# The last expert in two token halves, with the four engine orders drawn anew

## The edit

For expert 15 alone, G, U, RG, RU, GL, MN, AC, D and AD take a part: 0 for tokens 0 to 255, 1 for tokens 256 to 511. Part 1 uses the other bank of the gate, the up and the down products. Every `up` now also waits for the low weights, as `gate` did. The order lists of TensorE, ScalarE, VectorE and GpSimd are new from front to end; shown are the attention's start and the stretches from expert 0 on where the changed code acts.

```diff
 TENSOR_ORDER
-idle.0.2 idle.0.7 idle.0.3 xt.B q.B xt.A r.B k q.A r.A idle.0.6 v K.0 idle.0.2 pr.B.0 pr.B.1 K.1 M.0.0 M.0.1 M.0.2 pr.B.2
+idle.0.2 idle.0.7 idle.0.3 xt.B q.B xt.A r.B k q.A r.A v idle.0.6 K.0 idle.0.2 pr.B.0 pr.B.1 K.1 M.0.0 M.0.1 M.0.2 pr.B.2
...
-rT.3 rT.2 U.5 bi.2 bi.3 G.5 D.0 D.1 D.2 U.6 U.7 G.6 G.7 U.8 U.9 D.3 D.4 G.8 G.9 D.5 U.10 U.11 G.10 D.6 D.7 G.11 U.12 U.13 D.8
-G.12 G.13 D.9 U.14 G.14 D.10 D.11 D.12 U.15 G.15 D.13 D.14 D.15
+rT.3 G.4 bi.2 bi.3 G.5 D.0 D.1 D.2 U.6 U.7 G.6 G.7 U.8 D.3 U.9 G.8 D.4 D.5 G.9 U.10 U.11 G.10 G.11 D.6 D.7 D.8 U.12 U.13 G.12
+D.9 G.13 D.10 U.14 D.11 G.14 D.12 U.15.0 G.15.0 D.13 G.15.1 U.15.1 D.14 D.15.0 D.15.1
 SCALAR_ORDER
-RU.9 GL.6 GL.7 RG.8 RG.9 GL.8 GL.9 RU.10 RU.11 RG.10 GL.10 RG.11 RU.12 RU.13 GL.11 RG.12 RG.13 GL.12 GL.13 RU.14 RG.14 GL.14
-RU.15 RG.15 GL.15
+GL.6 GL.7 RU.8 RU.9 RG.8 RG.9 GL.8 GL.9 RG.10 RU.10 RU.11 RG.11 GL.10 GL.11 RU.12 RU.13 RG.12 GL.12 RG.13 GL.13 RU.14 RG.14
+GL.14 RG.15.0 RU.15.0 GL.15.0 RG.15.1 RU.15.1 GL.15.1
 VECTOR_ORDER
-x2n.2 lg.0 cs.0 x1.3 rt.0 x2n.3 lg.1 lg.2 cs.1 x2l.3 cs.2 rt.1 lg.3 bi.0 cs.3 rt.2 lo.5 rt.3 bi.1 AC.0 bi.2 bi.3 AC.1 AC.2
-AC.3 AD.0 AD.1 lo.6 lo.7 AC.4 AC.5 AD.2 AD.3 AD.4 AC.6 AD.5 AC.7 AC.8 AC.9 AD.6 AD.7 AC.10 AD.8 AC.11 AD.9 AC.12 AC.13 AD.10
-AD.11 AC.14 AD.12 AD.13 AC.15 AD.14 AD.15
+x2n.2 lg.0 cs.0 x1.3 rt.0 x2n.3 lg.1 lg.2 cs.1 x2l.3 lo.5 lg.3 rt.1 cs.2 cs.3 rt.2 rt.3 bi.0 bi.1 lo.6 AC.0 bi.2 bi.3 AC.1
+AC.2 AC.3 AD.0 AD.1 AD.2 AC.4 AC.5 AD.3 lo.7 AD.4 AD.5 AC.6 AC.7 AC.8 AC.9 AD.6 AD.7 AC.10 AC.11 AD.8 AD.9 AC.12 AD.10 AC.13
+AD.11 AD.12 AC.14 AD.13 AC.15.0 AD.14 AC.15.1 AD.15.0 AD.15.1
 POOL_ORDER
-rs.2 x2l.2 rs.3 MN.0 MN.1 MN.2 MN.3 MN.4 MN.5 MN.6 MN.7 MN.8 MN.9 MN.10 MN.11 MN.12 MN.13 MN.14 MN.15
+rs.2 x2l.2 rs.3 MN.0 MN.1 MN.2 MN.3 MN.4 MN.5 MN.6 MN.7 MN.8 MN.9 MN.10 MN.11 MN.12 MN.13 MN.14 MN.15.0 MN.15.1
...
+LAST_PARTS = 2
+def bank_of(e, part):
+    return e + part if e == E - 1 else e
+def columns_of(e, part):
+    if e == E - 1:
+        return slice(S // LAST_PARTS * part, S // LAST_PARTS * (part + 1))
+    return TOKENS[part]
 def turns(e, part=None):
+    if e == E - 1:
+        return len(PARTS) + e - SPLIT + 1 + part
...
 def last_of_bank(e, part):
+    if e == E - 1:
+        return turns(e - 2 + part)
...
             def up(e, part=None):
+                pe.wait_ge(low_w, e // 2 + 1)
                 await_inputs(e, part)
...
-                first_products(e, 1, ps_s[:, 2 + e % 2, :], TOKENS[part]).then_inc(up_mm, 1)
+                first_products(e, 1, ps_s[:, 2 + bank_of(e, part) % 2, :], columns_of(e, part)).then_inc(up_mm, 1)
-            def down_product(e):
-                pe.wait_ge(act_done, e + 1)
+            def down_product(e, part=None):
+                pe.wait_ge(act_done, e + 1 + (part or 0))
...
-                    pe.wait_ge(acc_done, e - RING + 1)
-                for i in range(NT):
-                    last = pe.first(mm(down_bank[e % 4][:, cols(i)], acts[:, e % RING, cols(i)], dn_s[:, e, :], start=True, stop=True))
+                    pe.wait_ge(acc_done, bank_of(e, part) - RING + 1)
+                for i in range(NT) if part is None else HALF_TILES["AB"[part]]:
+                    last = pe.first(mm(down_bank[bank_of(e, part) % 4][:, cols(i)], acts[:, e % RING, cols(i)], dn_s[:, e, :], start=True, stop=True))
...
-            def gated(e):
-                dve.wait_ge(glu_done, e + 1)
-                dve.wait_ge(clip_done, e + 1)
+            def gated(e, part=None):
+                dve.wait_ge(glu_done, e + 1 + (part or 0))
+                dve.wait_ge(clip_done, e + 1 + (part or 0))
+                at = columns_of(e, part)
```

More of the change, by code:

```diff
@@ L63 @@
 TENSOR_ORDER = """
-idle.0.2 idle.0.7 idle.0.3 xt.B q.B xt.A r.B k q.A r.A idle.0.6 v K.0 idle.0.2 pr.B.0 pr.B.1 K.1 M.0.0 M.0.1 M.0.2 pr.B.2
-pr.B.3 M.0.3 pr.B.4 pr.B.5 M.0.4 M.0.5 pr.B.6 pr.B.7 pr.A.0 M.0.6 pr.A.1 M.0.7 pr.A.2 pr.A.3 M.1.0 M.1.1 pr.A.4 M.1.2 pr.A.5
-T.0 M.1.3 pr.A.6 M.1.4 pr.A.7 M.1.5 M.1.6 idle.0.1 S.0.3.0 S.0.3.1 M.1.7 M.2.0 S.0.0.0 S.0.0.1 M.2.1 S.0.1.0 M.2.2 S.0.1.1
-M.2.3 T.1 S.0.2.0 M.2.4 S.0.2.1 M.2.5 gr.0 M.2.6 M.2.7 S.1.3.0 S.1.3.1 M.3.0 gr.1 M.3.1 M.3.2 S.1.0.0 S.1.0.1 M.3.3 M.3.4 gr.2
@@ L68 @@
[L68 to L72, removed]
@@ L73 @@
-U.2.1 rT.0 G.2.1 idle.4.2 G.3.1 U.3.1 U.0.2 lg.3 G.0.2 U.1.2 bi.0 rT.1 U.2.2 G.1.2 bi.1 G.2.2 idle.4.4 U.3.2 U.4 G.3.2 G.4
-rT.3 rT.2 U.5 bi.2 bi.3 G.5 D.0 D.1 D.2 U.6 U.7 G.6 G.7 U.8 U.9 D.3 D.4 G.8 G.9 D.5 U.10 U.11 G.10 D.6 D.7 G.11 U.12 U.13 D.8
-G.12 G.13 D.9 U.14 G.14 D.10 D.11 D.12 U.15 G.15 D.13 D.14 D.15
+idle.0.2 idle.0.7 idle.0.3 xt.B q.B xt.A r.B k q.A r.A v idle.0.6 K.0 idle.0.2 pr.B.0 pr.B.1 K.1 M.0.0 M.0.1 M.0.2 pr.B.2
+pr.B.3 pr.B.4 pr.B.5 M.0.3 M.0.4 pr.B.6 pr.B.7 M.0.5 pr.A.0 M.0.6 pr.A.1 M.0.7 M.1.0 pr.A.2 pr.A.3 pr.A.4 M.1.1 M.1.2 pr.A.5
@@ new lines @@
+M.1.3 T.0 M.1.4 pr.A.6 pr.A.7 M.1.5 M.1.6 idle.0.1 S.0.3.0 S.0.3.1 M.1.7 M.2.0 S.0.0.0 S.0.0.1 M.2.1 S.0.1.0 M.2.2 S.0.1.1
+M.2.3 T.1 S.0.2.0 M.2.4 S.0.2.1 M.2.5 gr.0 M.2.6 M.2.7 S.1.3.0 S.1.3.1 M.3.0 M.3.1 gr.1 gr.2 M.3.2 M.3.3 S.1.0.0 S.1.0.1 gr.3
+M.3.4 M.3.5 S.1.1.0 S.1.1.1 M.3.6 M.3.7 S.1.2.0 flip V.0.0 spread V.0.1 T.2 M.4.0 M.4.1 S.1.2.1 S.2.2.0 S.2.2.1 M.4.2 M.4.3
+S.2.0.0 M.5.0 S.2.0.1 M.5.1 S.2.1.0 S.2.1.1 T.3 V.0.2 V.0.3 T.4 M.5.2 S.3.2.0 S.3.2.1 S.3.0.0 M.5.3 M.6.0 S.3.0.1 S.3.1.0
+M.6.1 M.7.0 S.3.1.1 S.4.1.0 S.4.1.1 T.5 V.1.0 T.6 V.1.1 oT.0 S.4.0.0 S.4.0.1 M.7.1 onT.0 S.5.1.0 S.5.1.1 V.1.2 S.5.0.0 S.5.0.1
@@ new lines @@
+y.0 S.6.0.0 oT.1 S.6.0.1 T.7 V.2.0 onT.1 V.2.1 y.1 x2.0 S.7.0.0 S.7.0.1 idle.3.2 oT.2 idle.3.7 onT.2 idle.3.3 x2.1 y.2 V.3.0
+U.0.0 G.0.0 oT.3 U.1.0 U.2.0 lg.0 onT.3 G.1.0 x2.2 G.2.0 y.3 G.3.0 U.3.0 lg.1 G.0.1 G.1.1 U.0.1 U.1.1 lg.2 G.2.1 x2.3 U.2.1
+U.3.1 rT.0 G.3.1 idle.4.5 idle.4.2 lg.3 U.0.2 U.1.2 idle.4.4 G.0.2 G.1.2 U.2.2 rT.1 bi.0 G.2.2 U.3.2 G.3.2 bi.1 U.4 U.5 rT.2
+rT.3 G.4 bi.2 bi.3 G.5 D.0 D.1 D.2 U.6 U.7 G.6 G.7 U.8 D.3 U.9 G.8 D.4 D.5 G.9 U.10 U.11 G.10 G.11 D.6 D.7 D.8 U.12 U.13 G.12
@@ L79 @@
 xc.B xc.A q0.B k0 k1 q1.B vv Kl.0 q0.A pr.B.0 pr.B.1 Kl.1 q1.A pr.B.2 pr.B.3 pr.B.4 pr.B.5 pr.B.6 pr.B.7 pr.A.0 pr.A.1 pr.A.2
-pr.A.3 pr.A.4 mT.0 pr.A.5 pr.A.6 pr.A.7 E.0.3.0 E.0.3.1 E.0.0.0 E.0.0.1 E.0.1.0 mT.1 E.0.1.1 E.0.2.0 E.0.2.1 E.1.3.0 E.1.3.1
+pr.A.3 pr.A.4 pr.A.5 mT.0 pr.A.6 pr.A.7 E.0.3.0 E.0.3.1 E.0.0.0 E.0.0.1 E.0.1.0 mT.1 E.0.1.1 E.0.2.0 E.0.2.1 E.1.3.0 E.1.3.1
 E.1.0.0 E.1.0.1 E.1.1.0 E.1.1.1 E.1.2.0 mT.2 E.1.2.1 E.2.2.0 E.2.2.1 E.2.0.0 E.2.0.1 E.2.1.0 E.2.1.1 mT.3 mT.4 E.3.2.0 E.3.2.1
[L82 to L85, removed]
-RU.9 GL.6 GL.7 RG.8 RG.9 GL.8 GL.9 RU.10 RU.11 RG.10 GL.10 RG.11 RU.12 RU.13 GL.11 RG.12 RG.13 GL.12 GL.13 RU.14 RG.14 GL.14
-RU.15 RG.15 GL.15
+E.3.0.0 E.3.0.1 E.3.1.0 oc.0 E.3.1.1 mT.5 mT.6 E.4.1.0 E.4.1.1 E.4.0.0 E.4.0.1 E.5.1.0 onT.0 E.5.1.1 oc.1 E.5.0.0 E.5.0.1
+E.6.0.0 E.6.0.1 mT.7 onT.1 oc.2 x2.0 E.7.0.0 E.7.0.1 onT.2 x2.1 oc.3 RU.0.0 RG.0.0 RU.1.0 RU.2.0 onT.3 RG.1.0 x2.2 lexp.0
+RG.2.0 RG.3.0 RU.3.0 RG.0.1 RU.0.1 RU.1.1 RG.1.1 x2.3 RU.2.1 RU.3.1 lexp.1 lexp.2 RG.2.1 RG.3.1 RU.0.2 RU.1.2 rT.0 RG.0.2
+RG.1.2 RU.2.2 rT.1 lexp.3 RG.2.2 RU.3.2 GL.0 rT.2 rT.3 RG.3.2 GL.1 GL.2 GL.3 RU.4 RU.5 RG.4 RG.5 RU.6 RU.7 GL.4 GL.5 RG.6 RG.7
+GL.6 GL.7 RU.8 RU.9 RG.8 RG.9 GL.8 GL.9 RG.10 RU.10 RU.11 RG.11 GL.10 GL.11 RU.12 RU.13 RG.12 GL.12 RG.13 GL.13 RU.14 RG.14
+GL.14 RG.15.0 RU.15.0 GL.15.0 RG.15.1 RU.15.1 GL.15.1
 """.split()
@@ L91 @@
 st.B av.B st.A av.A xn.B xn.A qc.B qs.B qa.B kc ka qc.A kl ql.B k2 qs.A q2.B qa.A Kh.0 ql.A Kh.1 M.0.0 M.0.1 M.0.2 q2.A M.0.3
-M.0.4 M.0.5 M.0.6 M.0.7 cut.0 M.1.0 M.1.1 M.1.2 M.1.3 M.1.4 M.1.5 M.1.6 M.1.7 M.2.0 cut.1 M.2.1 M.2.2 M.2.3 M.2.4 M.2.5 M.2.6
-M.2.7 M.3.0 M.3.1 M.3.2 M.3.3 M.3.4 M.3.5 wm wtop M.3.6 wsq cut.2 wsc M.3.7 M.4.0 M.4.1 M.4.2 M.4.3 M.5.0 cut.3 cut.4 lo.0
-lo.1 M.5.1 M.5.2 M.5.3 M.6.0 cut.5 M.6.1 M.7.0 cut.6 lo.2 lo.3 lo.4 on.0 M.7.1 cut.7 x1.0 on.1 x2n.0 x1.1 on.2 x2n.1 x1.2 on.3
-x2n.2 lg.0 cs.0 x1.3 rt.0 x2n.3 lg.1 lg.2 cs.1 x2l.3 cs.2 rt.1 lg.3 bi.0 cs.3 rt.2 lo.5 rt.3 bi.1 AC.0 bi.2 bi.3 AC.1 AC.2
-AC.3 AD.0 AD.1 lo.6 lo.7 AC.4 AC.5 AD.2 AD.3 AD.4 AC.6 AD.5 AC.7 AC.8 AC.9 AD.6 AD.7 AC.10 AD.8 AC.11 AD.9 AC.12 AC.13 AD.10
-AD.11 AC.14 AD.12 AD.13 AC.15 AD.14 AD.15
+M.0.4 M.0.5 M.0.6 M.0.7 M.1.0 cut.0 M.1.1 M.1.2 M.1.3 M.1.4 M.1.5 M.1.6 M.1.7 M.2.0 cut.1 M.2.1 M.2.2 M.2.3 M.2.4 M.2.5 M.2.6
+M.2.7 M.3.0 M.3.1 M.3.2 M.3.3 wm M.3.4 M.3.5 M.3.6 wtop M.3.7 wsq cut.2 cut.3 wsc M.4.0 M.4.1 M.4.2 lo.0 M.4.3 cut.4 M.5.0
+M.5.1 lo.1 M.5.2 M.5.3 M.6.0 cut.5 M.6.1 cut.6 on.0 M.7.0 M.7.1 cut.7 x1.0 on.1 lo.2 x2n.0 x1.1 on.2 x2n.1 x1.2 lo.3 lo.4 on.3
+x2n.2 lg.0 cs.0 x1.3 rt.0 x2n.3 lg.1 lg.2 cs.1 x2l.3 lo.5 lg.3 rt.1 cs.2 cs.3 rt.2 rt.3 bi.0 bi.1 lo.6 AC.0 bi.2 bi.3 AC.1
+AC.2 AC.3 AD.0 AD.1 AD.2 AC.4 AC.5 AD.3 lo.7 AD.4 AD.5 AC.6 AC.7 AC.8 AC.9 AD.6 AD.7 AC.10 AC.11 AD.8 AD.9 AC.12 AD.10 AC.13
+AD.11 AD.12 AC.14 AD.13 AC.15.0 AD.14 AC.15.1 AD.15.0 AD.15.1
 """.split()
 POOL_ORDER = """
```

(50 more changed lines are left out.)

## The program it belongs to

```python
x = x + attn(layernorm(x), wq, wk, wv, wo)      # 16 heads of 8, 4 kv heads, rotary, causal softmax
x = x + moe(layernorm(x), ...)                  # 16 experts, each token takes 4

def moe(x, router_w, router_b, gate_up_proj, gate_up_bias, down_proj, down_bias):
    topv, topi = top_k(x @ router_w + router_b, 4)
    scores = one_hot(topi) weighted by softmax(topv)          # tokens x 16
    gu = einsum('th,ehf->tef', x, gate_up_proj) + gate_up_bias
    gate = minimum(gu[..., ::2], 7.0)
    up = clip(gu[..., 1::2], -7.0, 7.0)
    act = (up + 1.0) * gate * sigmoid(gate * 1.702)
    expert_out = einsum('tei,eih->teh', act, down_proj) + down_bias
    return einsum('te,teh->th', scores, expert_out)
```

## Baseline

| what | value |
|---|---|
| median of two runs | 110.61 us (110.59 to 110.62) |
| the profiled execution's own time | 110.71 us |
| span of its slowest core (core 7), by the trace | 109.1 us |
| spans of the eight cores | 108.2 to 109.1 us |
| granted TensorE clock, mean per core | 0.986 to 0.998 |
| TensorE busy | 100.5 us (92%) |
| VectorE busy | 88.4 us (81%) |
| ScalarE busy | 80.1 us (73%) |
| GpSimd busy | 58.9 us (54%) |
| chain that ended last | TensorE 68%, VectorE 15%, ScalarE 9% |

### Profiler output for the unedited kernel

How to read it: one execution, slowest core, us unless ns; L and a number is a source line. 1 busy time by engine, 2 the same in 40 slices (tenths; PEclk the granted TensorE clock), 3 DMA queues, 4 the chain that set the end, 5 groups by cost and what they waited for, 6 DMA issues and landing times.

```text
span 109.1 us, 2296 instructions; the slowest of 8 cores (108.2 to 109.1 us)
## 1 busy us (share of the span) xinstructions
PE 100.5 (92%) x782; PEld 64.2 (59%) x782; DVE 88.4 (81%) x264; ACT 80.1 (73%) x165; POOL 58.9 (54%) x72
## 2 busy tenths in 40 slices
PE   4998989999999999999999999999999999999740
PEld 1364847765674563625526577764947766777630
DVE  0783999999996699999726288886998999889980
ACT  4002596768986396999975799999999999994700
POOL 6970000004040499999997323299399929965500
PEclk9999999999999999999999999999999999999995
DMA  1999998600000000000000000000000000000003
GB/s 50 148 244 342 358 342 217 258 6 0 9 0 0 0 0 6 3 0 0 0 0 0 0 6 0 3 0 6 0 0 0 0 0 6 3 0 3 0 0 96
DMA packets 2748, 5.74 MB, mean 53 GB/s; under 512 B 672, under 2 KB 2096, under 8 KB 2480
## 3 DMA queue, kind: packets, MB, share of 16 engines
q1 hardware_dynamic: 2736, 5.60, 17.4%
HBM read 5.33 MB, written 0.26 MB: 51 GB/s over the span
## 4 chain that ended last, share of the span: by engine, by line
PE 68%; DVE 15%; ACT 9%; issue 2%; POOL 2%; DVEq 0%; ACTq 0%
PE ps_s L636 14%; PE ps_m L689 7%; DVE negmax L939 6%; PE ps_o L568 5%; PE ps_s L554 5%; PE ps_o L441 4%; PE ps_s L507 4%; PE ps_m L528 4%; PE ps_x L689 4%; PE ps_o L689 3%; ACT low L800 3%; ACT glu L791 3%; PE ps_o L644 2%; DVE gu_lo L931 2%; PE ps_s L528 2%
## 5 line engine op out<-in xcount | busy, mean ns | idle before, releaser
L426 POOL TENSOR_SCALAR low<-low 128x512 f32<-128x512 f32 x16 | 25.3, 1583 | 10.9 <-ACT low L800 10.0
L756 ACT ACTIVATE probs<-ps_s 128x512 f32<-128x512 f32 x40 | 21.5, 601 | 2.3 <-PE ps_s L554 2.1
L636 PE MATMUL ps_s<-x2hl,gu_hi 128*128 128x512 f16 (+2 forms) x96 | 21.0, 309 | 0.3 <-DVE x2hl L900 0.3
L411 POOL TENSOR_SCALAR_AFFINE_SELECT probs<-probs 128x512 f32<-128x512 f32 x16 | 9.7, 633 | 21.5 <-ACT probs L756 21.4
L939 DVE TENSOR_REDUCE negmax<-ps_m 128x1 f32<-128x512 f32 (+3 forms) x30 | 18.0, 633 | 0.0
L800 ACT ACTIVATE low<-ps_s,up_b,w_neg 128x512 f32<-128x512 f32 (+2 forms) x24 | 14.7, 644 | 1.6 <-PE ps_s L636 1.6
L636 PE MATMUL ps_s<-x2hl,gu_lo 128*128 128x512 f16 (+2 forms) x48 | 14.5, 308 | 0.0
L791 ACT ACTIVATE glu<-ps_s,gate_b,w_neg 128x512 f32<-128x512 f32 (+2 forms) x24 | 14.4, 640 | 0.0
L401 POOL TENSOR_SCALAR gu_hi<-gu_s,w_scale 128x512 f16<-128x512 f32 x8 | 13.1, 1656 | 0.6 <-DVE w_scale L924 0.6
L554 PE MATMUL ps_s<-Qs,Ks 128*128 128x512 bf16 x40 | 12.4, 380 | 0.0
L1019 DVE SCALAR_TENSOR_TENSOR acts<-low,glu 128x512 f32<-128x512 f32 x16 | 10.8, 708 | 1.5 <-ACT glu L805 1.5
(11 more groups left out here) (174 smaller groups left out, 187.1 us busy)
## 6 DMA issues: line engine op xcount, KB each, us to landing
gu_s<-gate_up SPq DMA_DIRECT2D x1, 2048.0 KB, 13.7
dn_s<-down SPq DMA_DIRECT2D x1, 1024.0 KB, 14.3
selq_s<-sel_q SPq DMA_DIRECT2D x1, 768.0 KB, 8.6
con<-consts SPq DMA_DIRECT2D x1, 384.5 KB, 5.8
X<-x SPq DMA_DIRECT2D x2, 128.0 KB, 2.7
con_a<-consts_a SPq DMA_DIRECT2D x1, 256.0 KB, 6.4
out<-y_out SPq DMA_DIRECT2D x4, 64.0 KB, 1.6
selk_s<-sel_k SPq DMA_DIRECT2D x1, 192.0 KB, 6.4
```

The source lines that it names most:

```text
L426: pool.first(g.tensor_scalar(low[:, e % RING], low[:, e % RING], 2 * LIMIT, None, ALU.min)).then_inc(clip_done, 1)
L636: last = pe.first(mm(bank[:, at], w[:, e, which, :], x2hl[:, xp, at], start=(k == 0), stop=(k == 2)))
L756: act.first(a.activation(probs[:, slot(t, j), kk, half, :], ps_s[:, s % SCORE_BANKS, :], ACT.Exp)).then_inc(exp_done, 1)
```

## Forecast, written ahead of the run

The prediction took TensorE and VectorE together to bound the kernel, with VectorE owning the end. From 110.6 us it took 0.25 for the split and 0.45 for the low weight piece: 109.9 us, range 109.0 to 111.0.

## Measured

Faster: a run takes 0.54% less time than it did.

The changed kernel takes 109.99 us (median, 109.78 to 110.14) where the kernel before takes 110.61 us; the ratio is 0.9946, 95% interval 0.9934 to 0.9958, so about 0.60 us less (0.0054 of 110.61).

What follows compares the result with a forecast made beforehand.

Steps and rivals of the forecast that it cites:

- Neither can be relieved alone: From 94 to 100 us: TensorE busy 6.00 of 6.00 us and VectorE 5.47, so relieving only one gains nothing.
- the end belongs to VectorE: Behind TensorE's last full stretch: VectorE sets the end, still owing additions of 2.28, products of 0.68, and 1.12 us twice.
- What the split can remove is the 0.35 us hole: VectorE's idle time before the last addition: halving expert 15 removes it, less about 0.1 us, gaining 0.25 us.
- The low weight piece moved ahead of expert 0's activation product: Near 80 us: half of 1.41 us fills VectorE's 1.02 us idle; up to 0.7 us, counted as 0.45 us gained.
- The other reorderings in the attention stages I count as zero: Attention stages: the remaining changes of order were counted as neither gain nor loss.
- case for a slower kernel: Late last half, costly half clip and attention holes of some half a microsecond give about 111.2 us; chance of slower 0.03.
- down product 13 between the halves: End of the experts: expert 13's down product stands between expert 15's halves, so the last half might come late.
- A half of the clip might cost much more than half of 1.48 us: Last expert's clip: halving it might cost much more than half each; part of the slower case of about 111.2 us.

## Afterwards

### Why the prediction had the time right and its steps wrong

The main cause of the measured -0.60 us (110.61 to 109.99 us) is in two places that the prediction did not price. The four output stores go out from one queue, one every 0.46 us, while VectorE finishes an output tile every 0.26 us; with the last expert in halves two of the stores leave while the second half is still computed, and the time from the last addition to the end of the span falls from 2.56 to 2.15 us (-0.41). The new order of the down products and additions of experts 9 to 14 fills most of two waits of VectorE for down products (0.53 and 0.46 us), and the way from expert 0's activation product to the last addition falls from 31.41 to 31.04 us (-0.37). Runs that build the change up part by part divide this into +0.09 for the halves, -0.53 for the new order of experts 9 to 14 and +0.07 for the other new orders. Against them stands a loss of 0.21 us on the way to expert 0's activation product. The sum is -0.57 us.

Step by step:

- **"Neither can be relieved alone", and the end belongs to VectorE: held in part.** TensorE is busy 6.00 of 6.00 us between 94 and 100 us before and after. With the last expert in halves and the lists otherwise as before, VectorE's queue up to the last expert's product is unchanged, so its last addition does not come earlier. But with TensorE as full as ever, VectorE was relieved of most of its two waits there once the down products came earlier in TensorE's queue. And the end of the span belongs to the stores, not to VectorE.
- **"What the split can remove is the 0.35 us hole", less 0.1, so 0.25 us: failed.** The hole in front of the last addition is 0.34 to 0.35 us in every kernel. From the end of the last activation product to the last addition it was 1.39 us before (104.04 to 105.43), of which expert 14's additions of 1.12 us filled all but the hole; with halves the same way is 0.87 us (104.64 to 105.51), but only the first half's additions of 0.60 us are there to fill it. With the last expert in halves and nothing else changed, the last addition came 0.09 us later, close to the 0.1 us that the prediction set for the extra instructions.
- **The stores: not in the sum at all.** The prediction stopped at the last addition and left out what follows. Holding the first store of the changed kernel until three output tiles are ready, with no computation moved, cost 0.98 us; issuing two of the four stores of the kernel before from ScalarE's queue gained 0.58 us (110.03 us), as much as the whole change.
- **The low weight piece moved ahead of expert 0's activation product, 0.45 us: failed.** With the piece moved alone, on top of the halves, the kernel took 110.25 us, against 110.21 without. VectorE's next wait, for expert 4's gelu on ScalarE, grew from 0.45 to 1.11 us and took it all. ScalarE was busy 12.00 of 12.00 us between 76 and 88 us, so VectorE could not gain there.
- **"The other reorderings in the attention stages I count as zero": 0.21 us off.** Every kernel with the new lists needs 59.00 us from the first maximum to expert 0's activation product, every kernel with the lists of before there 58.77 to 58.79. The traces point at what VectorE now makes ahead of the second routing weights, low weight piece 5 above all (0.75 us): these come 1.00 us later, TensorE idles 0.49 us for them (0.27 us, for another tile, before), ScalarE then waits 0.22 us for a gate product, and its first gelu starts 0.20 us later. No run moved these jobs alone, so that cause is read and not shown. The prediction had named such a hole, of half a microsecond, in its case for a slower kernel; 0.21 us came.
- **The new order of experts 9 to 14: overlooked.** Put alone on top of the halves it brought the kernel to 109.59 us, 0.62 below the halves alone and 0.40 below the whole change (0.30 of this is in the stages behind the loads). Without the halves it brings nothing: with all the new lists and expert 15 undivided, the way from expert 0's product to the last addition was 31.41 us as before, because down product 13 then stands behind all of expert 15's products and VectorE waits 0.45 us for it. That kernel was 0.25 us slower than before. The prediction had counted down product 13 between the halves as a risk; it is what lets the order pay.
- **A half of the clip might cost much more than half of 1.48 us: it did not.** Each half took 0.84 us.

So two wrong terms (-0.25 and -0.45, in sum -0.70) came near what three others gave (-0.41, -0.37 and +0.21, in sum -0.57). That 109.9 us was so near the measured 109.99 is luck.

### What to carry to other kernels

Follow the end of a kernel past the last computation: where several stores leave one queue, compare the spacing of the issues with the rate at which the tiles are made, and let some leave early or from a second queue. The Trainium skill, on the page "Perfetto Trace Analysis" under "DMA Optimizations", says that balancing DMAs over the engines that can issue them may help where descriptor generation is the bottleneck; the kernel before with its stores on two queues agrees, with 0.58 us gained. That it is the descriptors that hold one queue to 0.46 us per store is not shown by any run here.

An engine's idle time that another job could fill is only worth something if the engine's next wait does not end at the same moment anyway; look at the next waits after the gap, not only at the gap. An engine that is busy all the time can still be asked for its results in a better order, as TensorE was here. And two parts of a change can be worth +0.25 us (the new lists) and -0.35 us (the halves) alone and -0.60 together, so each is measured with and without the other.

### What the runs showed of the hardware

Where all four 64 KB stores leave from SyncE's queue, they are issued one every 0.46 us in every kernel here ((1.76 - 0.38) / 3), although one issue is recorded with 0.34 to 0.38 us. The data lands 1.6 us after its issue, from SyncE's queue and from ScalarE's. The Trainium skill, page "Perfetto Trace Analysis", section "DMA Instruction — HWDGE (DVE, Sync)", explains the record: it covers the lock wait, the generation of the descriptors and the push of the semaphore, and not the movement of the data. The trace agrees in that the movement is not in the record, with 0.38 us of record beside 1.6 us to landing.

The timing behind the loads is far more regular than the total. From the first maximum to expert 0's activation product the five kernels with the lists of before agree within 0.02 us (58.77 to 58.79) and the three with the new lists within 0.01 (59.00), while the stage before, which has the loads in it, varies between 15.58 and 15.91 us. A stage's difference of 0.1 us can be read from a trace, where the times of the changed kernel alone spread over 0.36 us (109.78 to 110.14).
